# Scores of a graph attention layer made on TensorE from transposed q and k, with transposed edge attributes kept in memory

## The edit

`second_layer` already transposes the attributes; each transposed group (128 x 512, 256 KB) is now also stored to memory, and `scores` loads it in that form in place of the rows, without transposes and copies of its own. Keys and q are now projected with channels on the partitions and 512 edges as columns (three products with the weight matrix as the stationary side), values alone keep the old form with half the columns. q times k is then a 128 x 512 product with channels on the partitions; the sum over a head and the mixing of the heads become one product of TensorE per 128 edges, against Wexp with each row repeated 16 times (128 x 8). VectorE copies the 32 columns of scores out of PSUM. The order of the stages in each engine's list changes.

```diff
+        attr_turned_rows = dram("attr_turned_rows", (NG * P, ROWS))
...
-        w_exp = sb("w_exp", [P, HEADS * HEADS])
+        w_exp = sb("w_exp", [P, HEADS])
...
+                        def store_attr(g, k, s, first):
+                            sp.wait_ge(attr_copied, g + 1)
+                            sp.dma_start(attr_turned_rows[bass.ds(g * P, P), :], attr_t[:, s, :]
+                                         ).then_inc(attr_stored[s], 16)
+                        ring_loop(sp, NG, 2, [(1, load), (3, load_x), (3, store_attr), (5, store)])
...
+                            if not first:
+                                act.wait_ge(attr_stored[s], 16 * k)
                             act.activation(attr_t[:, s, :], psum[1][:, :], ACT.Copy).then_inc(attr_copied, 1)
...
-                                sp.wait_ge(attr_turned, g - 1)
-                            sp.dma_start(attr[:, s, :, :], sorted_edges[bass.ds(g * ROWS + 1, ROWS), 0:D]
-                                         .rearrange("(p j) c -> p j c", j=J)).then_inc(attr_landed[s], 16)
...
+                        def load_attr(g, k, s, first):
+                            if not first:
+                                sp.wait_ge(v_mm, g - 1)
+                            sp.dma_start(attr_t[:, s, :], attr_turned_rows[bass.ds(g * P, P), :]
+                                         ).then_inc(attr_landed[s], 16)
+                        ring_loop(sp, NG, 4, [(1, half(load)), (2, half(load_attr))])
...
+                        def multiply(g, k, s, first):
+                            dve.wait_ge(q_mm, g + 1)
+                            dve.wait_ge(k_ready, g + 1)
+                            if not first:
+                                dve.wait_ge(score_mm, g - 1)
+                            dve.tensor_tensor(qk[:, s, :], psum[0][:, :], keys[:, s, :], ALU.mult).then_inc(qk_done, 1)
                         def score(g, k, s, first):
-                            dve.wait_ge(q_mm, g + 1)
-                            dve.wait_ge(kv_ready, g + 1)
-                            if not (first and g == 0):
-                                dve.wait_ge(vec, 2 * g + 1)
-                            else:
-                                dve.wait_ge(vec, 1)
-                            dve.tensor_tensor(qk[:, :], psum[0][:, :], keys[:, s % 2, :], ALU.mult).then_inc(qk_done, 1)
-                            dve.wait_ge(qk_done, g + 1)
-                            dve.tensor_reduce(qk_sum[:, :], qk[:, :].rearrange("p (n d) -> p n d", d=HEAD_DIM),
-                                              AX_X, ALU.add).then_inc(vec, 1)
-                            dve.wait_ge(vec, 2 * g + 2)
-                            for j in range(J):
-                                last = dve.tensor_tensor(
-                                    mixed[:, j * 64:(j + 1) * 64].rearrange("p (o h) -> p o h", h=HEADS),
-                                    qk_sum[:, j * HEADS:(j + 1) * HEADS].unsqueeze(1).to_broadcast([P, HEADS, HEADS]),
-                                    w_exp[:, :].rearrange("p (o h) -> p o h", h=HEADS), ALU.mult)
-                            last.then_inc(vec, 1)
-                            dve.wait_ge(vec, 2 * g + 3)
+                            dve.wait_ge(score_mm, g + 1)
+                            dve.wait_ge(vec, 1)
                             if not first:
                                 dve.wait_ge(placed[s], 16 * J * k)
-                            dve.tensor_reduce(line[:, s, :, 0:HEADS],
-                                              mixed[:, :].rearrange("p (j o h) -> p j o h", j=J, h=HEADS), AX_X, ALU.add)
+                            dve.tensor_copy(line[:, s, :, 0:HEADS],
+                                            psum[3][:, 0:J * HEADS].rearrange("p (j h) -> p j h", j=J))
                             dve.tensor_copy(line[:, s, :, HEADS + 1],
                                             is_self[:, bass.ds(g, 1), :].rearrange("p a j -> p (a j)"))
                             dve.tensor_copy(line[:, s, :, HEADS], src_s[:, bass.ds(g, 1), :].rearrange("p a j -> p (a j)")
                                             ).then_inc(score_done, 1)
-                        ring_loop(dve, NG, 4, [(4, score), (2, half(measure)), (2, half(encode)), (2, half(factors)),
-                                               (3, half(pick)), (2, half(spread_own))])
+                        ring_loop(dve, NG, 4, [(4, half(multiply)), (2, half(measure)), (4, score), (2, half(factors)),
+                                               (2, half(encode)), (3, half(pick)), (2, half(spread_own))])
...
-                        def copy_attr(g, k, s, first):
-                            act.wait_ge(attr_turned, g + 1)
-                            if not first:
-                                act.wait_ge(kv_mm, g - 1)
-                            act.activation(attr_t[:, s, :], psum[1][:, :], ACT.Copy).then_inc(attr_copied, 1)
-
-                        def copy_kv(g, k, s, first):
-                            act.wait_ge(kv_mm, g + 1)
-                            if not (first and s < 2):
+                        def copy_keys(g, k, s, first):
+                            act.wait_ge(k_mm, g + 1)
+                            if not first:
                                 act.wait_ge(qk_done, g - 1)
+                            act.activation(keys[:, s, :], psum[3][:, :], ACT.Copy, scale=SCALE).then_inc(k_ready, 1)
+                        def copy_values(g, k, s, first):
+                            act.wait_ge(v_mm, g + 1)
                             if not first:
                                 act.wait_ge(placed[s], 16 * J * k)
-                            for n in range(2):
-                                kv = psum[3 + n][:, :].rearrange("p (j w d) -> p j w d", j=2, w=2)
-                                act.activation(jd(keys[:, s % 2, :])[:, 2 * n:2 * n + 2, :], kv[:, :, 0, :], ACT.Copy,
-                                               scale=SCALE)
-                                last = act.activation(line[:, s, 2 * n:2 * n + 2, KEYS:KEYS + D], kv[:, :, 1, :],
-                                                      ACT.Copy)
-                            last.then_inc(kv_ready, 1)
+                            act.activation(line[:, s, :, KEYS:KEYS + D], jd(psum[4][:, :]), ACT.Copy
+                                           ).then_inc(v_ready, 1)
...
-                        ring_loop(act, NG, 4, [(2, half(copy_attr)), (3, half(copy_turned)), (2, half(root)), (2, normalise),
-                                               (3, copy_kv), (2, half(table)), (2, half(take)), (3, ready),
+                        ring_loop(act, NG, 4, [(2, half(root)), (3, half(copy_turned)), (2, normalise), (3, half(copy_keys)),
+                                               (3, copy_values), (2, half(table)), (2, half(take)), (3, ready),
                                                (0, half(index))])
...
-                            turn_tiles(pe, psum[0], hs[:, s], False).then_inc(src_turned, 1)
-
-                        def turn_attr(g, k, s, first):
-                            pe.wait_ge(attr_landed[s], 16 * (k + 1))
-                            if not (first and g == 0):
-                                pe.wait_ge(q["turned_ready"], g)
-                            turn_tiles(pe, psum[1], attr[:, s], True).then_inc(attr_turned, 1)
...
-                        def project_kv(g, k, s, first):
-                            pe.wait_ge(attr_copied, g + 1)
+                        def project_k(g, k, s, first):
+                            pe.wait_ge(attr_landed[s], 16 * (k + 1))
                             pe.wait_ge(spread, g + 1)
                             if not (first and g == 0):
-                                pe.wait_ge(kv_ready, g)
+                                pe.wait_ge(score_done, g)
+                            pe.matmul(psum[3][:, :], w_kv[:, 0:D], hd_t[:, s, :], start=True, stop=False)
+                            pe.matmul(psum[3][:, :], w_ekv[:, 0:D], attr_t[:, s, :], start=False, stop=True
+                                      ).then_inc(k_mm, 1)
+                        def project_v(g, k, s, first):
+                            if not (first and g == 0):
+                                pe.wait_ge(v_ready, g)
                             for j in range(J):
-                                o = psum[3 + j // 2][:, (j % 2) * 2 * D:(j % 2 + 1) * 2 * D]
-                                pe.matmul(o, in_order(hd_t[:, s, :], j), w_kv[:, :], start=True, stop=False)
-                                last = pe.matmul(o, in_order(attr_t[:, s, :], j), w_ekv[:, :], start=False, stop=True)
-                            last.then_inc(kv_mm, 1)
+                                o = psum[4][:, j * D:(j + 1) * D]
+                                pe.matmul(o, in_order(hd_t[:, s, :], j), w_kv[:, D:2 * D], start=True, stop=False)
```

(55 more changed lines are left out.)

## The computation

```python
H, HD = 8, 16
qg = (x @ Wq)[src].reshape(-1, H, HD)
kg = ((x @ Wk)[dst] * SCALE + edges @ Wek * SCALE).reshape(-1, H, HD)
scores = jnp.einsum('ehd,ehd->eh', qg, kg)
scores = scores @ Wexp                       # 8 x 8, mixes the heads
...                                          # softmax over the edges of one source
v_e = ((x @ Wv)[dst] + edges @ Wev).reshape(-1, HE, HD)
```

## The kernel as it stood

| what | before |
|---|---|
| time, median of 3 runs (us) | 4374.18 (4369.51 to 4381.75) |
| profiled execution (us), its span | 4404.1, 4402.4 |
| mean granted TensorE clock, whole program | 0.795 |
| busy share of the span: TensorE, weight loads, VectorE, ScalarE, GpSimd | 65%, 49%, 66%, 41%, 57% |
| `scores`, 3400 to 3500 us: TensorE, VectorE, ScalarE, GpSimd busy (us of 100) | 76.6, 59.9, 38.6, 53.4 |
| granted clock in that stretch; in 3300 to 3400 us; in 3950 to 4000 us | 0.92; 0.85; 0.83 |
| `second_layer`, 2900 to 3000 us: TensorE, VectorE busy (us of 100), clock | 80.1, 82.6, 0.86 |
| DMA share and GB/s, 2900 to 3000 us; 3400 to 3500 us | 0.63, 190; 0.33, 96 |
| VectorE per group in `scores`: head sum, four products together, second reduction (us) | 0.69, 0.63, 0.42 |
| VectorE: one pick, the place, the scan, the product q times k (us) | 0.69, 0.16, 1.28, 0.67 |
| TensorE: four transposes of one tile group (us) | 0.60 to 0.63 |
| ScalarE: copy of the transposed attributes (us) | 0.60 |

### One profiled run, no edit

How to read it: one execution, slowest core, us unless ns; L and a number is a source line. 1 busy time by engine, 2 the same in 40 slices (tenths; PEclk the granted TensorE clock), 3 DMA queues, 4 the chain that set the end, 5 groups by cost and what they waited for, 6 DMA issues and landing times. The chain is left out here.

```text
span 4402.4 us, 61944 instructions
## 1 busy us (share of the span) xinstructions
PE 2860.5 (65%) x13162; PEld 2160.8 (49%) x13162; DVE 2924.9 (66%) x7109; ACT 1814.4 (41%) x4372; POOL 2517.7 (57%) x2374
## 2 busy tenths in 40 slices
PE   5776405555556777767777748878857777773365
PEld 2332205555556766745555536556535555552344
DVE  7777505555556999958787758888845565564654
ACT  0444205445554666546777733333323343331000
POOL 0455315555555888757777746777744554551477
PEclk9888757777777888878888879898878898996555
DMA  1677994555556999947767746666522333333465
GB/s 37 164 186 194 139 34 145 151 161 160 157 153 223 345 344 342 345 160 248 248 239 248 249 170 187 190 196 190 189 81 89 92 99 90 93 99 44 117 171 137
DMA packets 710262, 760.30 MB, mean 173 GB/s; under 512 B 235942, under 2 KB 456028, under 8 KB 710186
## 3 DMA queue, kind: packets, MB, share of 16 engines
q1 hardware_dynamic: 615882, 608.96, 48.1%
q0 software_dynamic: 69056, 150.30, 11.3%
q10 hardware_dynamic: 25248, 0.20, 0.6%
HBM read 428.11 MB, written 356.75 MB: 178 GB/s over the span
## 5 line engine op out<-in xcount | busy, mean ns | idle before, releaser
L232 POOL DMA_INDIRECT l_hs<-h_table,l_idx x392 | 403.2, 1029 | 283.0 <-PE bank L224 106.4
L232 POOL DMA_INDIRECT c_xs<-x_table,c_idx_a x196 | 185.2, 945 | 370.0 <-DMA x_dst<-c_xd 194.7
L232 POOL DMA_INDIRECT sc_xs<-x_table,sc_idx x196 | 197.0, 1005 | 327.2 <-issue 306.8
L1016 PE MATMUL bank<-w_L_gnn_W1l,c_sums 128*128 128x128 f32 x392 | 135.7, 449 | 307.6 <-ACT c_hd_t L968 219.6
L578 POOL DMA_INDIRECT sorted_edges<-sort_edge_in,sort_place_u x196 | 201.6, 1028 | 219.6 <-ACT sort_place_u L641 172.9
L470 PE MATMUL bank<-sc_table,sc_hi_turned 98*128 98x512 f32 x392 | 225.2, 703 | 135.6 <-DVE sc_picked_cols L442 135.4
L2485 POOL DMA_INDIRECT out<-l_o,l_row x196 | 207.1, 1057 | 168.1 <-DVE l_o L2528 108.0
L1016 PEld LDWEIGHTS bank<-w_L_gnn_W1l,c_sums 128*128 128x128 f32 x392 | 110.3, 330 | 318.5 <-issue 318.1
L1821 POOL DMA_INDIRECT out<-l_ot,l_out_idx x196 | 228.0, 1163 | 67.2 <-issue 58.2
L232 POOL DMA_INDIRECT c_ys<-y_table,c_idx x196 | 202.4, 1033 | 88.9 <-issue 48.0
L2088 POOL DMA_INDIRECT by_source<-sc_line,sc_place_u x196 | 190.7, 973 | 81.6 <-issue 58.8
(11 more groups left out here) (342 smaller groups left out, 9799.5 us busy)
## 6 DMA issues: line engine op xcount, KB each, us to landing
c_xn<-x SPq DMA_DIRECT2D x196, 256.0 KB, 6.4
x_table<-l_x SPq DMA_DIRECT2D x147, 256.0 KB, 4.3
x_table<-x SPq DMA_DIRECT2D x49, 512.0 KB, 6.6
y_table<-c_yn SPq DMA_DIRECT2D x98, 256.0 KB, 4.9
c_yn<-y_table SPq DMA_DIRECT2D x98, 256.0 KB
h_table<-c_hn SPq DMA_DIRECT2D x98, 256.0 KB, 6.8
x_bare<-c_xhn SPq DMA_DIRECT2D x98, 256.0 KB, 6.8
l_xn<-x_bare SPq DMA_DIRECT2D x98, 256.0 KB, 2.9
```

The costliest lines, as they stand in the source:

```text
L232: pool.indirect_dma_start(into[:, s, j, :], None, table_ap, bass.IndirectOffsetOnAxis(ap=idx[:, s, j:j + 1], axis=0)).then_inc(done, 16)
L1016: pe.matmul(o, in_order(sums[:, s, :], j), weights["L0_gnn_W1l"][:, :], start=True, stop=False)
```

## Expected

The `scores` loop, TensorE's list plus VectorE's last pick, place, scan and q times k, was to take 16.4 us at full clock, 16.9 with dips: 1.1 us more times 49 groups, 54 us, giving 4428 us, range 4375 to 4485.

## Timing with the edit

The edit cost 2.6% of the run time.

The changed kernel takes 4489.06 us (median of 4 runs, 4481.62 to 4495.16) against 4371.85 us of the kernel before in the same comparison (4 runs): a ratio of 1.0258, 95% interval 1.0237 to 1.0280. It is slower by 117 us.

The account below looks back on a forecast made before the run.

Parts of the forecast that it names:

- TensorE's list: In `scores`: strided-stationary products cost 0.47 us at any width; values stay 3.8 us, scores cost 1.9, keys and q 2.7.
- The loop at full clock: In `scores`: one group's period, from q times k through TensorE's products to last pick, place and scan, 16.4 us.
- A wait of 0.4 us for the copy of the scores: In `scores`, after the score products: TensorE waits 0.4 us a group for their copy, counted in the 16.4 us.
- The step that failed: the clock: In `scores`: TensorE busy nearly throughout, so the clock dips less; 16.9 us a group against 16.4 at full clock.
- Storing the attributes: In `second_layer`: storing 12.5 MB of attributes should hide behind the stage's VectorE work.
- The way to a faster kernel that the prediction named: In `scores`: score products far below 0.47 us, full clock, period 15.2 us, kernel near 4345 us; chance of faster 0.15.

## Looking back

### Why the prediction missed

**Main cause, shown.** The kernel is slower because the change gives TensorE more work per group (15.8 us busy a group instead of 12.3, slow clock included, from its busy share and the period in `scores`), while TensorE still stops for VectorE once a group and is then granted half its clock. With VectorE's product q times k moved ahead of its picks, and nothing else, the kernel took 4305.37 us, a ratio of 0.9807 to the kernel before instead of 1.0258: the period, the time from one group to the next, fell from 18.10 to 14.04 us. So the 18.10 us are 14.04 us of TensorE's own list, 2.14 us of wait (70.5 us in 33 groups between 3300 and 3900 us), and, as the rest, 1.9 us lost to the halved clock that follows the wait. The records agree with that rest: from the transposes behind the wait to the first value product pass 6.92 and 8.19 us in two neighbouring groups, and 5.58 us in a group without the wait, at full clock. Before, the same sum was 14.4 us in a stretch at full clock and 1.35 us of clock on average, 15.76. The loop grew by 1.8 us and the loss to the clock by 0.6, in 48 groups 112 us of the 117.

In this loop the clock falls only with the wait, and what stands behind the wait sets how much is lost. With the eight-column score products kept and the wait gone, the clock was 1.00; with the wait kept and the score products widened to 128 columns it still fell in each group, for a shorter time, and the kernel took 1.0140 of the time before. How the loss divides between the wait and the weak products is not shown.

**TensorE's list: right.** The forecast was that a product with a strided 128x128 stationary operand costs 0.47 us whatever its columns, so that half as many value columns save nothing and the four eight-column score products cost 1.9 us. They took 1.93 us together, and with three of them left out a group took 1.93 us less, 93 us over 48 groups (ratio 1.0045 instead of 1.0258), 1.40 us of it the products themselves. Keys and q were forecast at 2.7 us and took 2.65 at full clock, with q times k moved ahead. The Trainium skill, "SBUF — State Buffer", tells in the section "Door 1: The DMA port swizzle", in its remark on SBUF cachelines, that each access which crosses to a new 16-byte line pays a penalty, and four fp32 columns are 16 bytes; the trace agrees in direction, with 0.47 us a product for a strided stationary operand against 0.26 us for the contiguous one of the old q (1.05 us for four products).

**The loop at full clock: right in size, with two errors that nearly cancel.** 16.4 us were forecast; 14.04 of list and 2.14 of wait make 16.2. A wait of 0.4 us for the copy of the scores was in the sum and hardly occurs (0.7 us in 33 groups). From the end of the lookup rows to the next transposes 2.9 us were forecast (last pick, place, scan and q times k); 3.2 and 3.5 us passed in two groups of the changed kernel. TensorE fills the first 1.25 of them with one-hot transposes and count products, so that only some 2 us are a wait.

**The step that failed: the clock.** "TensorE is busy nearly throughout, so I expect the clock to dip less, and 16.9 us a group" took TensorE's busy share (it did rise, from 78% to 87% in `scores`) for the clock. The granted clock was 0.88 over 500 us of the stage, 0.90 before. The wait of 2 us had been counted in the sum as time, but not as what it does to the work behind it: the next transposes and key products ran at half clock, which cost 1.9 us a group where 0.5 was allowed for. That is 1.4 us more; with the loop 0.2 us below its forecast, 1.2 us a group and 58 us in 48 groups are left, nearly the whole distance from the forecast 4428 us to 4489. With two useless 512-column products put into the wait, the clock rose to 0.95 and the kernel gained (1.0131 instead of 1.0258); without the wait the clock was 1.00. The Trainium skill, "TensorE: Matmul & The Clock Gate", section "HAM oscillation — how this bites in real kernels", tells of a loop in which a wait for a transfer in each tile sends the next tile's products off at the half clock, tile after tile; the runs here agree in kind, with a wait for VectorE: behind it the granted clock was 0.58 and 0.50 in two groups, and 1.00 where the wait was taken away.

**Storing the attributes: right.** `second_layer` took 549.4 us against 550.1 (first to last of its attribute products).

**The way to a faster kernel that the prediction named** (score products far cheaper than 0.47 us, and full clock) didn't come about: the products cost their 0.47 us. Full clock and a period below the old one did come, by an order of stages that the change doesn't have.

### What to carry to other kernels

Before moving work from one engine to another, write down the loop that closes a period: here VectorE was relieved and then waited 6.6 us for TensorE, whose longer list set the period. A short wait of TensorE for a late operand is to be priced twice, as time (2.14 us a group here) and as the clock of the work behind it (1.9 us); look for the operand's producer and whether it can run earlier in its own engine's list, in time in which it waits anyway. And price a product with a strided stationary operand by its weight load, not by its columns: it came every 0.47 us with 8, with 128 and with 256 columns.

### What the runs showed of the hardware

- A wait of 2.0 to 2.3 us once in 18 us was enough, with score products of eight columns behind it, to get TensorE half its clock in the dense products that follow (0.58 over 4 us of one group, 0.50 over 6 us of the next). The same eight-column products without the wait left it at 1.00 over 500 us.
- The length of the wait alone doesn't set the loss. The kernel before waited longer in each group, 2.9 us for the picks (110.1 us in 38 groups), with lookup products of 512 columns behind the wait, and lost less to the clock: 1.35 us a group instead of 1.9.
- What stands behind the wait changes how long the slow stretch lasts: with 128 columns in place of eight, the second key product ran at full clock (592 ns a record) instead of 901 ns on average, though the score products themselves took longer (443 ns a record instead of 368 on average at mixed clock).
- Adding two products per group made the kernel faster by 1.3% of the time before (1.0131 instead of 1.0258). As a cure such filler is poor: taking the wait away was worth 4.5% (0.9807).
